# A two-layer decoder: the first query weights issued from ScalarE's queue instead of SyncE's

**Trace summary.** The page is one execution under the profiler, slowest core; times in us unless marked ns, Lnnn a source line. Parts: engine busy times, 40 slices in busy tenths (PEclk is TensorE's granted clock), DMA queues, the critical chain, the costliest instruction groups (busy, mean ns, idle before and its releaser), DMA issues.

```text
span 210.7 us, 4507 instructions; the slowest of 8 cores (209.3 to 210.7 us)
## 1 busy us (share of the span) xinstructions
PE 199.4 (95%) x1487; PEld 184.2 (87%) x1487; DVE 153.7 (73%) x397; ACT 129.8 (62%) x323; POOL 143.6 (68%) x164
## 2 busy tenths in 40 slices
PE   7799989999999999999999999999996999999994
PEld 6497679999888898898999999998795789999993
DVE  1786987966657399664989999995486767488744
ACT  2446877778897730557667776678653459565640
POOL 3107799798795799895979787766642663677641
PEclk9789999999999999999999999999999999999999
DMA  5992469909900699802999999463440005000001
GB/s 89 279 312 78 144 233 215 329 18 299 325 28 2 167 194 219 308 26 37 177 316 327 310 267 314 160 162 140 149 149 0 3 0 149 5 2 3 2 0 50
DMA packets 15047, 31.54 MB, mean 150 GB/s; under 512 B 2304, under 2 KB 7728, under 8 KB 14896
## 3 DMA queue, kind: packets, MB, share of 16 engines
q1 hardware_dynamic: 15024, 31.25, 50.3%
HBM read 30.94 MB, written 0.30 MB: 148 GB/s over the span
## 4 chain that ended last, share of the span: by engine, by line
PE 75%; DVE 10%; POOL 7%; issue 2%; ACT 2%; DMA 2%; DVEq 0%; SPq 0%; POOLq 0%; ACTq 0%
PE bank L122 17%; PE bank L124 16%; PE bank L123 16%; POOL c_pairs L1171 4%; PE bank L677 2%; PE bank L674 2%; PE bank L675 2%; DMA x<-in_x 2%; PE bank L384 2%; PE bank L1722 2%; DVE a_rc L992 2%; DVE a_rs L993 2%; PE bank L386 1%; PE bank L385 1%; PE bank L1927 1%
## 5 line engine op out<-in xcount | busy, mean ns | idle before, releaser
L138 POOL TENSOR_TENSOR f_h_l<-f_h,f_h_h 128x256 fp32r<-128x256 f32 x39 | 32.6, 836 | 24.2 <-ACT f_h_h L134 24.2
L122 PE MATMUL bank<-f_xT_h,in_h 128*128 128x256 f32 (+1 forms) x164 | 46.3, 283 | 0.0
L124 PE MATMUL bank<-f_xT_h,in_l 128*128 128x256 f32 (+1 forms) x164 | 46.1, 281 | 0.0
L123 PE MATMUL bank<-f_xT_l,in_h 128*128 128x256 f32 (+1 forms) x164 | 46.0, 281 | 0.0
L138 POOL TENSOR_TENSOR in_l<-in_raw,in_h 128x512 fp32r<-128x512 f32 x26 | 34.6, 1331 | 2.5 <-ACT in_h L134 1.6
L134 ACT ACTIVATE in_h<-in_raw 128x1024 fp32r<-128x1024 f32 x21 | 22.2, 1058 | 16.4 <-PE bank L124 16.3
L122 PEld LDWEIGHTS bank<-f_xT_h,in_h 128*128 128x128 f32 (+1 forms) x164 | 30.8, 188 | 0.0
L123 PEld LDWEIGHTS bank<-f_xT_l,in_h 128*128 128x128 f32 (+1 forms) x164 | 30.8, 188 | 0.0
L124 PEld LDWEIGHTS bank<-f_xT_h,in_l 128*128 128x128 f32 (+1 forms) x164 | 30.7, 187 | 0.0
L122 PE MATMUL bank<-out_h,f_h_h 128*128 128x256 f32 (+1 forms) x82 | 23.9, 292 | 0.8 <-issue 0.4
L138 DVE TENSOR_TENSOR out_l<-out_raw,out_h 128x512 fp32r<-128x512 f32 x16 | 24.1, 1508 | 0.2
(11 more groups left out here) (232 smaller groups left out, 576.4 us busy)
## 6 DMA issues: line engine op xcount, KB each, us to landing
in_raw<-in_L_in SPq DMA_DIRECT2D x21, 512.0 KB, 6.4
out_raw<-in_L_out SPq DMA_DIRECT2D x21, 256.0 KB, 6.7
a_w_raw<-in_L_attn_in SPq DMA_DIRECT2D x3, 768.0 KB, 6.6
a_wo_raw<-in_L_attn_out SPq DMA_DIRECT2D x4, 512.0 KB, 5.2
taps_sb<-in_taps SPq DMA_DIRECT2D x1, 2048.0 KB, 11.7
f_spread<-weight_rows SPq DMA_DIRECT2D x4, 512.0 KB, 11.1
taps_sb<-delayed SPq DMA_DIRECT2D x1, 1408.0 KB, 13.3
a_w_raw<-in_L_attn_in SPq DMA_DIRECT2D x3, 256.0 KB, 5.3
```

Source lines behind the costliest of these rows:

```text
L122: pe.matmul(out, lh, rh, start=start, stop=False, **more)
L123: pe.matmul(out, lh, rl, start=False, stop=False, **more)
L124: return pe.matmul(out, ll, rh, start=False, stop=stop, **more)
L138: return eng.tensor_tensor(dst, src, hi.bitcast(F32), ALU.subtract)
```

**Starting point.**

| | before |
|---|---|
| median of 3 runs | 212.65 us (212.63 to 216.48) |
| the profiled execution, its own time | 212.53 us |
| its span by core, cores 0 to 7 | 209.4, 209.6, 210.2, 209.3, 209.7, 209.6, 209.9, 210.7 us |
| granted clock, mean | 0.999 to 1.000; core 7 0.992 |
| busy on core 7, share of the span | TensorE 95%, VectorE 73%, GpSimd 68%, ScalarE 62% |
| ScalarE's table load on core 7 | 0.73 to 2.01 us |
| DMA on core 7 from 0 to 16 us | 3.63 MB, mean 227 GB/s |
| chain that ended last, core 7 | TensorE 75%, VectorE 10%, GpSimd 7%, DMA 2% |

**Reference program.**

```python
x = x + _L0_attn_ref(_layernorm(x, axis=-1), L0_attn_Wq, L0_attn_Wk, L0_attn_Wv, L0_attn_Wo)
...
def _L0_attn_ref(x, Wq, Wk, Wv, Wo):
    ...
    q = (x @ Wq).reshape(B, S, N_HEADS, HEAD_DIM).transpose(0, 2, 1, 3)
    k = (x @ Wk).reshape(B, S, N_KV_HEADS, HEAD_DIM).transpose(0, 2, 1, 3)
    v = (x @ Wv).reshape(B, S, N_KV_HEADS, HEAD_DIM).transpose(0, 2, 1, 3)
    ...  # rotary embedding, causal softmax
    return out @ Wo
```

**Modification.** The two transfers of group 0's query weights keep their source, their destination and their semaphores. SyncE no longer issues them; ScalarE does, ahead of its first copy. All later transfers of SyncE keep their order and move up behind the identity.

```diff
@@ sync
         for b in range(B):
             sp.dma_start(x[:, b, :], dram["x"][b]).then_inc(core.x_loaded[b], 16)
         sp.dma_start(ident[:, :], dram["ident"]).then_inc(core.ident_loaded, 16)
-        for c in range(DC):
-            sp.dma_start(w_raw[:, 0, c, 0:GQ], w_in[0, :, c, 0:GQ]).then_inc(first_q_loaded[c], 16)
         sp.dma_start(w_raw[:, 0, :, GQ:GC], w_in[0, :, :, GQ:GC]).then_inc(first_kv_loaded, 16)
@@ scalar
+        for c in range(DC):
+            act.dma_start(w_raw[:, 0, c, 0:GQ], w_in[0, :, c, 0:GQ]).then_inc(first_q_loaded[c], 16)
         for b in range(B):
             x_hi(b)
             split_first_q(b)
```

**Estimate beforehand.** The first 15 us were taken as bound by transfer landings. On core 7 the freed issue and delayed x nearly cancel, elsewhere up to 0.9 us comes off: some 0.3 us gain, 212.3 us, 8 in 10 between 211.3 and 213.4.

**Outcome.** New time over old: 1.0073, so slower.

| | before | after |
|---|---|---|
| median of 8 executions | 212.7 us (212.53 to 216.48) | 215.0 us (213.53 to 218.43) |
| after / before, 95% interval | | 1.0073 (1.0048 to 1.0098) |
| the profiled execution, its own time | 212.53 us | 214.1 us |
| its span by core, 0 to 7 | 209.4 to 210.7 us | 211.1, 212.3, 212.0, 211.6, 211.7, 209.8, 210.6, 212.3 us |
| granted clock by core | 0.999 to 1.000, core 7 0.992 | 0.990, 0.992, 0.992, 0.991, 0.990, 0.998, 1.000, 0.992 |

The kernel became 0.7% slower. By the ratio that is 1.6 us (0.0073 x 212.7); the two medians are 2.3 us apart.

A forecast was written before the change was run, and what follows sets the result against it.

The forecast's parts named there:

- Where the stage is bound: First 15 us: bound by what lands when; second half of x last on core 7, group 1's weights on core 0's chain.
- SyncE is free 0.9 us earlier: SyncE's queue: without the two issues (0.90 us) everything behind starts 0.9 us sooner; 0.4 to 0.9 us reaches group 1's landing.
- Sharing costs about 0.7 us where x is last: Start, cores like 7: a third of the weights' 2.3 us of transfer falls ahead of x's second half, costing about 0.7 us.
- A shift at the start reaches the end nearly whole: First scores to end: cores 0 and 7 start scores 1.0 us apart, spans differ by 1.3 us, so shifts persist.
- The strongest way to the other side: Start, every core: x and identity share throughout with the weights, land 1.5 us later, nothing returned; about 214.0 us, no separate chance.

**Why the prediction was wrong.**

The forecast was a small gain, 212.3 us with 211.3 to 213.4 for the range; the kernel became slower by 0.73% (0.48% to 0.98%), with a median of 215.0 us.

**Main cause.** Issued at 0.74 us together with x, the 512 KB of query weights shared the DMA engines with x and the identity, which everything waits for. On core 7, the slowest of before, the second half of x was used at 6.93 us instead of 5.35; over all cores it was 5.46 to 6.93 us instead of 3.54 to 5.35. That core had its clock at half for some 3 us in both kernels, so its 1.6 us more (span 212.3 instead of 210.7) are the late x alone. Two cores with the full clock in both lost 0.2 and 0.7 us.

The clock is the second part. TensorE's warm-up ends at 5.5 to 6.6 us, so the engine now idled for 0.9 to 2.1 us ahead of its first turn, and on 41 of 56 core records (seven executions of eight cores; before: 5 of 72) its granted clock then was 0.50, that is 1.2 GHz instead of 2.4, for some 3 us of the projection. That cost about 1 us: of two cores that began the projection at 8.99 and 9.04 us, the one with this stretch took 211.7 us and the one at the full clock 210.6. With a longer warm-up in both kernels, which keeps most cores at the full clock, the late x cost 0.6 us per core.

The rule in the Trainium skill, "DMA: Bandwidth & Descriptors", Rules for kernel authors, is that spreading transfers over engines does not help bandwidth, since all run on the same 16 DMA engines and interleave, and saves only issue time. The trace agrees: on core 7 x went from 3.1 to 4.7 us from issue to landing while SyncE's issue time shrank by 0.95 us (group 1 issued at 3.89 us instead of 4.84).

Step by step:

- *Where the stage is bound: x on the slowest core, group 1's weights on another.* Right as a reading of before. It should have decided the case: the one transfer that was last on the slowest core was the one that the change put a competitor beside.
- *SyncE is free 0.9 us earlier, and 0.4 to 0.9 us of that reaches group 1's landing.* The first half is right, the second wrong. ScalarE split group 1 at 12.45 to 13.63 us before and at 12.06 to 14.63 after; on core 7 it was 13.32 instead of 13.54, but in the mean of the cores 13.05 instead of 12.96. On core 7 the transfer, issued 0.95 us earlier, took 9.4 us to land instead of 8.7. That it met the same bytes on the same engines is my reading; no run isolates it.
- *Sharing costs about 0.7 us where x is last, as a third of the weights' 2.3 us falls ahead of it.* This is the step that failed. The mechanism was right and the term was mis-sized: 1.6 us on core 7 (6.93 - 5.35). The gain that was to cancel it did not come, as said above. And it was charged to cores where x is last only, though x came 1.1 to 2.8 us later on every core. With two transfers of 8 KB each on the second queue at that moment, and the weights left with SyncE, x was at 3.61 to 5.26 us, and with the full ones held to 2.26 us at 3.55 to 4.82: so it was the bytes at that moment, and not the second queue as such.
- *A shift at the start reaches the end nearly whole.* Right: on core 7 the first scores start 1.61 us later and the span is 1.6 us longer. But it is incomplete. The sum had no term for TensorE's clock, though the profile of before showed it: core 7, with x at 5.35 us, was the only one at 0.992 and the slowest by 0.5 us. I read its 1.3 us over core 0 as the late start alone. The page "TensorE: Matmul & The Clock Gate" of the Trainium skill, What's actually happening, says that the clock is gated by how busy the engine has been recently, and is half when it is idle or cold. A run in which two waits at the head of ScalarE's program pushed its table load onto the path agrees: x on time, TensorE idle for 2.23 us on one core, then a clock of 0.50 from about 9 to 12 us, and the kernel 0.64% slower, to which the table load's own 1.28 us on the path added. How long the engine idled did not settle it alone, as another core of that run idled as long and kept the full clock.
- *The strongest way to the other side: x shares all the way with the weights, 1.5 us later on every core, 214.0 us.* This is close to what happened, and it had been left out of the range. The profiled execution took 214.1 us. That the number fits so well is partly luck: x came 1.1 to 2.8 us later, not 1.5 everywhere, and the clock had no part in the sum. Why the median, 215.0 us, lies above the profiled execution is not shown; in three of the seven executions compared the slowest core has a mean clock of 0.982 to 0.984 instead of 0.99, which points to more time at half the clock.

That SyncE's other transfers, moved up by 0.9 us, were what delayed x was ruled out: with them held until x had landed, the second statistics still started at 5.12 to 6.60 us, and the kernel was 1.5% slower than before. Nor is the later start of the whole stream of bytes needed for it (on core 7 hardly any byte moves before 2.8 us in the changed kernel, where before the transfers ran at 225 GB/s by 2.1 us). With the longer warm-up, one core of the changed kernel had its first 100 KB as early as before, at 2.37 us, and its second statistics still started at 6.20 us instead of 3.73. Left open is what makes the stream start later, by 0.3 to 1.0 us over the cores of the profiled executions. The two small transfers on the second queue did not bring it, but no run isolates it. Left open too is why, of cores that idled alike, some lose the clock and some do not.

**What to carry to other kernels.**

A transfer on a second queue still shared the DMA engines, and x came 1.1 to 2.8 us later for it. Before moving a transfer to another engine's queue, list what is in flight at its new moment of issue, and see whether the transfer that all wait for is among it. Price every delay ahead of TensorE's first real work twice, once as the delay and once by what the granted clock does when the warm-up ends before the data are there. With eight cores and the slowest one counting, a stretch at half the clock need not be common: 5 of 72 core records were enough to touch three of nine executions of the kernel before, and 41 of 56 touched all seven of the changed one.

**What was not expected of the hardware.**

- A DMA issue on ScalarE did not wait for the engine's running work: with a table load from 0.74 to 2.02 us, the two transfers were issued at 1.09 us. Only a wait on a semaphore of the tiny copy behind the load held them to 2.26 us.
- ScalarE's table load came late in one run: with two semaphore waits at the head of its program it moved from 0.73 us to 6.42 us on core 6, behind the wait for the turned x, and its 1.28 us stood on the path.
- A difference of 0.35 us in the moment of issue mattered: with ScalarE's transfers at 1.09 us instead of 0.74, the halves of x were used at 3.43 and 4.83 us on core 7 instead of 4.47 and 6.93, and the identity, issued at 1.65 us, took 6.3 us to land.
